# Three of the transposes ahead of the attention loop moved from the DMA queue to TensorE

### What does this kernel compute?

```python
x = L0_attn_hidden_states                      # (4, 1024, 256)
xn = _layernorm(x, axis=-1)
s = _L0_attn_ref(xn, ...)                      # 16 heads of 128
g = _silu(_L0_ffn_ref(xn, W1, W2, W3))
x = x + s * g

# _L0_attn_ref, C = S // 4 compressed entries, TOPK = 8, WIN = 128
q = apply_rope(rmsnorm(heads(xn @ Wq + bq), qn_w), pos)
entries = einsum('bcr,bcrh->bch', softmax(xn @ Wcmp + bcmp by 4 rows), xn by 4 rows)
ck = apply_rope(rmsnorm(entries @ Wk + bk, kn_w), block_ends)
cv = entries @ Wv + bv
tv, ti = top_k(causal(q . ck * scale), TOPK)   # ctx_sparse: softmax over the 8 best, times cv
lk = apply_rope(rmsnorm(heads(xn @ Wlk + blk), kn_w), pos)
lv = heads(xn @ Wlv + blv)
ctx_local = softmax(band(q . lk * scale)) @ lv # each window of 128 and the one before
out = ((ctx_sparse + ctx_local) * 0.5) @ Wo + bo

# _L0_ffn_ref
out = fwht(silu(x @ W1.T) * (x @ W3.T)) @ W2.T
```

### What was edited?

Units 0, 1 and 2 are no longer split before the transpose. TensorE turns the float32 `rot` of such a unit, four transposes of 128x128, into a projection bank (a new kind of job, `TURN`, with places in `ORDER`). ScalarE and VectorE then split the bank straight into `khl` or `qhl`; the waits for these units are on `lo_done` instead of a DMA lane. Turns 0 and 1 stand on TensorE between `entries` and `project(2)`, turn 2 between `order_values` and `project(3)`. From unit 3 on all is as before, with the waits for reuse of `rhl` and of the lanes shifted by three units.

```diff
-LANES = 4
+LANES, BY_PE = 4, 3
...
-PROJ, VAL, HAD, FFU, DOWN, WOUT = range(6)
+PROJ, TURN, VAL, HAD, FFU, DOWN, WOUT = range(7)
...
-    jobs[START] = [(PROJ, 0), (PROJ, 1), (FFU, 0), (FFU, 1), (FFU, 2), (PROJ, 2), (FFU, 3), (FFU, 4), (PROJ, 3),
-                   (PROJ, 4), (PROJ, 5)]
+    jobs[START] = [(PROJ, 0), (PROJ, 1), (FFU, 0), (FFU, 1), (FFU, 2), (TURN, 0), (TURN, 1), (PROJ, 2), (FFU, 3),
+                   (FFU, 4), (TURN, 2), (PROJ, 3), (PROJ, 4), (PROJ, 5)]
...
+        def turned_to(n, half):
+
+            kind, g, j, _ = CHAIN[n]
+            return qhl[:, (g * QT + j) % 2, half, :, :] if kind == QRY else khl[:, half, :, j * P:j * P + P]
+
         def turned_in(eng, n):
 
-            eng.wait_ge(lane_in[n % LANES], 16 * (n // LANES + 1))
+            if n < BY_PE:
+                eng.wait_ge(lo_done, n + 1)
+            else:
+                eng.wait_ge(lane_in[n % LANES], 16 * ((n - BY_PE) // LANES + 1))
...
                 sp.wait_ge(lo_done, n + 1)
-                if n >= LANES:
+                if n >= LANES + BY_PE:
                     turned_in(sp, n - LANES)
...
-            turn_heads(0)
-            turn_heads(1)
             sp.wait_ge(ckv_done, 1)
             sp.dma_start(wof[:, :, :].rearrange("p h d -> p (h d)"), wo).then_inc(wo_in, 16)
-            turn_heads(2)
             turn_heads(3)
...
             def high(n):
                 kind, g, j, _ = CHAIN[n]
+                if n < BY_PE:
+                    act.wait_ge(proj_done, PLACE[TURN, n] + 1)
+                    act.activation(turned_to(n, 0), bank_of(TURN, n)[:, :].rearrange("p (h d) -> p h d", h=HG),
+                                   ACT.Copy).then_inc(hi_done, 1)
+                    return
...
-                if n >= 2:
+                if n >= 2 + BY_PE:
...
             def low(n):
                 dve.wait_ge(hi_done, n + 1)
+                if n < BY_PE:
+                    dve.tensor_tensor(turned_to(n, 1), bank_of(TURN, n)[:, :].rearrange("p (h d) -> p h d", h=HG),
+                                      turned_to(n, 0), ALU.subtract).then_inc(lo_done, 1)
+                    return
...
+            def turn_heads(n):
+                kind, g, j, _ = CHAIN[n]
+                bank_ = turn_of(TURN, n)
+                if kind == KEY:
+                    pe.wait_ge(k_scaled, k_count(g, j))
+                else:
+                    pe.wait_ge(rotated, n + 1)
+                for h in range(HG):
+                    ins = pe.matmul(bank_[:, h * P:h * P + P], rot[:, n % RB, h, :], ident, start=(h == 0),
+                                    stop=(h == HG - 1), is_transpose=True)
+                ins.then_inc(proj_done, 1)
...
-                    done = {PROJ: biased, VAL: v_done, HAD: had_done, FFU: hid_done, DOWN: y_done,
+                    done = {PROJ: biased, TURN: lo_done, VAL: v_done, HAD: had_done, FFU: hid_done, DOWN: y_done,
...
             entries(range(NT // 2, NT))
+            turn_heads(0)
+            turn_heads(1)
             project(2)
             compressed_rows()
             up(3)
             up(4)
             turn_compressed()
             order_values()
+            turn_heads(2)
             project(3)
```

### What does the profiler show before the change?

One profiled execution on the slowest core, in us unless ns is written; L12 is line 12 of the kernel. 1 busy time (PEld: TensorE's weight loads), 2 busy tenths in 40 slices (PEclk: granted clock), 3 DMA queues, 4 the chain that ended last, 5 costly groups with the idle time before them and its releaser, 6 DMA issues.

```text
span 336.1 us, 6527 instructions; the slowest of 8 cores (329.8 to 336.1 us)
## 1 busy us (share of the span) xinstructions
PE 301.3 (90%) x1966; PEld 234.1 (70%) x1966; DVE 243.9 (73%) x752; ACT 236.4 (70%) x674; POOL 212.7 (63%) x271
## 2 busy tenths in 40 slices
PE   8398974978999999999998988899999999899974
PEld 8387762545878787777675766576777788778753
DVE  0897543698999679787999998958788686645521
ACT  1354544399997979797988669569878596857730
POOL 4237534698987655759799999976875734502220
PEclk9899797899999999999999999799999999999999
DMA  6995291132463131126531522501331111110000
GB/s 158 307 314 180 70 304 34 31 95 64 120 102 62 33 95 31 34 62 172 176 65 31 120 40 45 139 6 36 62 64 32 35 31 33 31 43 6 18 18 16
DMA packets 44579, 27.86 MB, mean 83 GB/s; under 512 B 38624, under 2 KB 40800, under 8 KB 44032
## 3 DMA queue, kind: packets, MB, share of 16 engines
q1 hardware_dynamic: 44544, 27.44, 32.5%
HBM read 17.47 MB, written 0.52 MB: 54 GB/s over the span
## 4 chain that ended last, share of the span: by engine, by line
PE 63%; ACT 17%; DVE 10%; issue 5%; DMA 3%; POOL 1%; DVEq 0%; ACTq 0%
PE proj L1143 14%; PE context L1216 13%; PE proj L1341 9%; PE score L1143 6%; PE turn L1199 6%; PE proj L1320 5%; ACT pt L709 4%; PE proj L1331 4%; DMA wof<-x 2%; ACT prob L657 2%; ACT prob L660 2%; ACT sq L610 2%; ACT rhl L650 1%; DVE rhl L864 1%; DVE y L855 1%
## 5 line engine op out<-in xcount | busy, mean ns | idle before, releaser
L484 POOL TENSOR_TENSOR rot<-y,tabc 128x512 f32<-128x512 f32 x36 | 46.6, 1296 | 49.4 <-issue 30.7
L709 ACT ACTIVATE pt<-turn 128x512 f32<-128x512 f32 (+1 forms) x64 | 34.2, 534 | 38.1 <-PE turn L1199 37.6
L509 POOL TENSOR_SCALAR prob<-prob,rden 128x256 f32<-128x256 f32 x64 | 34.3, 538 | 35.2 <-DVE rden L926 35.2
L1216 PEld LDWEIGHTS context<-pt,cvf 128*128 128x128 f32 x192 | 29.2, 191 | 21.6 <-ACT pt L709 18.1
L1216 PE MATMUL context<-pt,cvf 128*128 128x128 f32 x192 | 35.2, 293 | 7.8 <-ACT pt L709 6.8
L864 DVE TENSOR_TENSOR rhl<-rot,rhl 128x512 f16<-128x512 f32 x36 | 32.1, 895 | 11.2 <-ACT rhl L650 11.1
L1216 PE MATMUL context<-pt,vf 128*128 128x128 f32 x256 | 39.5, 277 | 0.0
L657 ACT ACTIVATE prob<-sloc,nm,rq 128x256 f32<-128x256 f32 x64 | 37.7, 590 | 0.8 <-DVE nm L907 0.7
L1199 PE MATMUL turn<-cs,prob 128*128 128x128 f32 x224 | 35.4, 275 | 0.4 <-POOL prob L509 0.4
L1143 PE MATMUL proj<-wch,xnh 128*128 128x512 f16 x80 | 30.7, 384 | 4.1 <-POOL wcl L469 3.5
L1216 PEld LDWEIGHTS context<-pt,vf 128*128 128x128 f32 x256 | 34.2, 194 | 0.0
(11 more groups left out here) (137 smaller groups left out, 784.0 us busy)
## 6 DMA issues: line engine op xcount, KB each, us to landing
wst<-wqkv SPq DMA_DIRECT2D x12, 512.0 KB, 4.4
qkb_in<-qkb SPq DMA_DIRECT2D x8, 256.0 KB, 3.7
wof<-wo SPq DMA_DIRECT2D x1, 2048.0 KB, 8.3
stage<-w1t SPq DMA_DIRECT2D x1, 1024.0 KB, 15.7
stage<-w3t SPq DMA_DIRECT2D x1, 1024.0 KB, 19.3
stage<-w2t SPq DMA_DIRECT2D x1, 1024.0 KB, 6.5
wof<-x SPq DMA_DIRECT2D x1, 640.0 KB, 7.3
w2f<-tables SPq DMA_DIRECT2D x1, 528.0 KB, 13.7
```

Source lines behind the costliest of these rows:

```text
L484: pool.tensor_tensor(to, of, over_heads(tabc[:, tab, :]), ALU.mult).then_inc(rot_parts, 1)
L509: pool.tensor_scalar(prob[:, m % PB, C:W], prob[:, m % PB, C:W], rden[:, m % PB, 1:2], 1.0, ALU.mult, ALU.mult).then_inc(p_ready, 1)
L709: act.activation(pt[:, i, 0:cols], T[:, 0:cols], ACT.Copy).then_inc(pt_ready, 1)
L1216: ins = pe.matmul(X[q % 2][:, h * P:h * P + P], v, pt[:, i, cols], start=(n == 0), stop=(n == len(jobs) - 1))
```

### How fast was the old version?

| | |
|---|---|
| time before, median of 3 (lowest, highest) | 337.96 us (337.64, 338.24) |
| profiled execution: its own time | 337.88 us |
| span in its profile, slowest core (all cores) | 336.1 us (329.8 to 336.1) |
| busy in the span: PE, DVE, ACT, POOL | 301.3, 243.9, 236.4, 212.7 us |
| share of the chain that ended last: PE, ACT, DVE, DMA | 63%, 17%, 10%, 3% |
| granted TensorE clock, mean by core | 0.974 to 0.990 |

### What was predicted before the run?

Ahead of the attention loop a chain of short dependent steps, not any engine's work, bounds the slowest core. 3.2 - 0.9 = 2.3 us from the wait plus about 0.7 us from the clock: 3.0 of 337.96, predicting 334.9 us, range 332.5 to 337.6.

### What happened to the run time?

The kernel now needs 0.52% less time.

The change takes 336.02 us (median of 12 runs), against 337.96 us before (median of 12): a ratio of 0.9948, 95% interval 0.9930 to 0.9966, so 0.5% faster. Beside the experiments it was timed again, at 335.98 us against 337.91 us, ratio 0.9931 (0.9900 to 0.9962). A few runs of either kernel were over 340 us because one die ran at a lower clock; the ratios leave them out.

A forecast was written before the change was run, and what follows sets the result against it.

The forecast's parts named there:

- The wait's own size: Ahead of the attention loop: unit 2's DMA transpose, 3.2 us with issue, goes; the first score starts about 2.2 us earlier.
- the turns of units 0 and 1: On TensorE ahead of project(2) and the compressed rows: 0.44 us each at full clock, pushing the chain back about 0.9 us.
- Unit 2's own turn: On TensorE while ScalarE is still busy with the compressed copies: 0.44 us at full clock, costing nothing on the chain.
- GpSimd as the next gate: Ahead of VectorE's first top-8: key scaling on GpSimd holds it next, its end moving from 57.98 to 58.9 us.
- The loop's start: At the start of the attention loop, VectorE's first top-8: about 3.0 us earlier.
- What reaches the end: From the loop to the kernel's end: nearly all of the 3.0 us is carried through, also on the other slow cores.
- The clock: TensorE after the wait, 52 to 62 us: granted clock 0.66 stays up instead, giving 1.3 us back, about 0.7 us in the sum.

### Why was the prediction right, and the term that was mis-sized?

The prediction said: the DMA transpose of unit 2 is on the chain and goes (3.2 us), turns 0 and 1 push it back (0.9 us), the clock stays up, the loop starts 3.0 us earlier and carries that to the end, 334.9 us. It was measured at 336.02 us, 1.9 us faster than 337.96 us. (The sum has 2.3 us for the wait where the text ahead of it says 2.2 us, and 337.96 - 3.0 is 334.96; neither matters here.)

- **Main cause.** TensorE used to stand idle for 4.4 us, waiting for the DMA transpose of the first query unit (unit 2), and on the four slowest cores its granted clock fell to 0.66 in the ten microseconds that hold the wait. The change cuts the wait to 0.8 us and the clock stays at 1.00 on all eight. With unit 2 alone turned by TensorE the kernel took 335.8 us; with units 0 and 1 alone turned by TensorE it took 339.7 us, 1.0036 times the kernel before. So turning unit 2 makes the whole gain, and turning the key units 0 and 1 takes some of it back.
- **The wait's own size: right.** Counted from the first matmul of the entries, on cores of like clock, the first score came 2.2 us earlier, which is 3.1 us from unit 2's turn (measured with it alone) less 0.9 us for the turns of units 0 and 1. Unit 2's own turn was forecast to cost nothing and did: in the profile after, the turn ends at 52.65 us and ScalarE, busy till then with feed-forward work and the compressed keys and values, takes it up at 53.24 us; and with unit 2 alone turned by TensorE the bias of unit 3 came 18.54 us behind the entries, against 18.55 us before. The 0.9 us came out on cores at the lower clock too, though the two turns take 1.76 us there and not 0.88 us; the forecast had priced them at the full clock, and that it held on such cores was luck.
- **GpSimd as the next gate: right.** The high float16 half of unit 3, the next key unit, started 3.0 us earlier (24.22 us behind the entries instead of 27.19 us), just behind GpSimd's key scaling, as forecast.
- **The loop's start: mis-sized.** 3.0 us were forecast and 2.6 us measured (25.9 us behind the entries instead of 28.5 us). The missing 0.4 us is one VectorE instruction, the low half of unit 3: 0.73 to 0.74 us on every core before, 1.07 to 1.08 us on every core after. On the slowest core after it starts at 60.01 us while GpSimd rotates the next unit from 59.27 to 60.54 us, so it has 0.53 us of that instruction ahead of it, and it takes 0.53 + 0.55 us. That sum holds throughout the profile: on this core 33 low halves are such instructions, 23 of them began with 0.19 us or more of a GpSimd instruction left, and each took that rest and 0.53 to 0.56 us more; nine of the other ten took 0.68 to 0.70 us. The same stretch before, core 7:

```profile
61.44 1.27 POOL L484 TENSOR_TENSOR rot<-y,tabc 128x512 f32<-128x512 f32 x1 [3.46 <-DVE y L855]
...
62.52 0.73 DVE L864 TENSOR_TENSOR rhl<-rot,rhl 128x512 f16<-128x512 f32 x1 [1.22 <-ACT rhl L650]
...
62.66 1.17 POOL L487 TENSOR_TENSOR rot<-y,tabs 128x256 f32<-128x256 f32 x1
```

  There only 0.19 us of GpSimd's instruction were left at 62.52 us, and its next one had to wait instead: it took 1.17 us, where the same instruction of the unit before had taken 0.73 us. The Trainium skill, page "SBUF — State Buffer", section "SBUF: two separate sides", says that a VectorE instruction with two SBUF inputs and a GpSimd instruction that reads SBUF exclude each other, and that the one that starts first makes the other wait. The rows agree but for a small part: the VectorE instructions end 0.13 to 0.16 us sooner than a full wait and then 0.69 us of their own would make it.
- **What reaches the end: mis-sized.** The loop did carry the gain: from its first top-8 to the end a core takes 272.9 us (or 271.8 us) in both kernels. But 3.0 us were counted for every core that ends late, and the gain depends on the core: 2.6 us where the clock had been low around the entries and again after the wait, 1.6 to 2.5 us on cores at the upper clock around the entries, and about 2.1 us on the three that had been low from 34 to 52 us (27.4 us before, against 25.4 us on the two after that were low only from 42 to 52 us, so these are not quite of one kind). The mean over all cores fell by 2.2 us (333.4 to 331.2 us), the time, which is that of whichever core ends last, by 1.9 us.
- **The clock: mis-sized, without effect on the sum.** The prediction had the clock give 1.3 us back, on the projection of unit 4 alone (2.58 us to 1.31 us), of which 0.7 us were to count beside 2.3 us from the wait. From the first score to the bias of unit 4 the clock gives 1.9 us (4.06 us to 2.19 us), as the first scores ran slowly too. With 16 filler matmuls (their result unread) in the wait of the kernel before and nothing else changed, the wait for the transpose stayed, the clock held at 1.00, and the loop began 1.9 us earlier; that kernel took 336.02 us, as much as the change. So the clock is no small extra to the wait: alone it gives 1.9 of the 2.6 us, and cutting the wait on top of that gives 0.7 us more, because the loop then waits for GpSimd. The two overlap, and no run cut the wait at the low clock, so what the wait is worth alone isn't shown. The Trainium skill, page "TensorE: Matmul & The Clock Gate", section "What's actually happening", says that the low clock is the default and that activity lifts it; the filler runs agree, with 1.00 from 52 to 62 us where it was 0.66 without fillers.
- **What stays open.** The granted clock also falls to 0.89 from 200 to 215 us on some cores and not on others, for 1.1 us: on five of eight before, on four of eight and in a second profile on all eight after. It has no visible tie to the change and blurs times by that much. It was missing on all eight cores in the profile of the kernel with 16 fillers, so how much of that kernel's time is the fillers' doing is open too; the 1.9 us are read at the loop's start, ahead of it. Nor does every wait lower the clock: on three cores before TensorE waited 3.6 us and the clock behind was 1.00.

### What carries over to other kernels?

Price a wait of TensorE on the chain together with what the engine does right after it: here a 3.1 us transpose cost 3.1 us at the first score, but 1.9 us of its effect on the loop was the slow clock behind it, and filler matmuls of the right length (3.7 us in a 4.4 us wait) won as much time as moving three transposes, though by the loop's start 0.7 us less. Move only the transfer that the next consumer waits for: the two others were issued more than ten microseconds before the query unit's (from 40.5 us on, against 53.3 us, in the profile before), and moving them too cost 0.9 us of the chain. When a chain is shortened, look for the pairs of VectorE and GpSimd instructions that will now overlap.

### What had not been expected of the hardware

- A float32 matmul of 128x128 stands in the trace as two records of 0.11 us each at the upper clock (60 records for 30 matmuls, 6.86 us), and a float32 transpose of the same size as one (four in 0.44 us, and eight in 1.76 us at the lower clock).
- The distances between landmarks repeat to a few hundredths of a microsecond between cores of the same clock (19.66, 19.66 and 19.67 us to the first score on three cores of one profile), except where a transfer lands late, while the time of the slowest core spreads by 2.3 us over ten runs of the same kernel (334.16 to 336.49 us). An effect of half a microsecond ahead of the loop is read with ease from such distances and hardly from times.
